# An attention and experts kernel: eight batches per pass of its loop, and another order within a batch

### What does this kernel compute?

```python
x = x + attention(layernorm(x), mask, ctx, Wq, Wk, Wv, Wo, gate)
x = x + experts(layernorm(x), router_w, w1, w2)

def attention(h, mask, adapter, Wq, Wk, Wv, Wo, gate):
    q, k, v = heads(h @ Wq), heads(h @ Wk), heads(h @ Wv)
    q, k = rope(q), rope(k)
    w = softmax(q @ k.T * inv_sqrt_d + mask)
    out = w @ v
    a_k, a_v = heads(adapter @ Wk), heads(adapter @ Wv)
    out = out + tanh(gate) * softmax(q @ a_k.T * inv_sqrt_d) @ a_v
    return out @ Wo
```

### What does the change do?

The loop takes eight batches per pass, three passes, and batches 28 and 29 stand behind it one by one. Within a step, on TensorE: the head stacks are made at units 6, 7, 8, 9, 10, 11, 13, 15 instead of 7 to 13 and 15; the scores of the next batch at units 8 to 14; the attention output's back transposes at units 7, 10, 14 instead of 6, 10, 14; the output's transposes at unit 2 instead of 0, h's transposes and the router a unit later; the values' projection of x ahead of the last adapter scores, and x's transposes ahead of the context's values' projection. ScalarE, VectorE and GpSimd take their parts in an order to match. No operation is added or left out.

```diff
--- before.py
+++ after.py
@@ -38,11 +38,14 @@
 GROUPS = NH // 4
 VW = HD + 1
 VC = 32
+LOOP = 8
 LB = 4
 SLOTS = 2 * T // P + NE - 1
 TAB = 16
 TERMS = ((0, 0), (0, 1), (1, 0))
-STACK_AT = (7, 8, 9, 10, 11, 12, 13, 15)
+STACK_AT = (6, 7, 8, 9, 10, 11, 13, 15)
+SCORES_AT = (8, 9, 10, 11, 12, 13, 14)
+BACK_AT = (7, 10, 14)
 
 
 class Batch:
@@ -256,9 +259,11 @@
         near(Batch(0, 1), (-2,))
         near(Batch(0, 2), ())
         near(Batch(0, 3), ())
-        with eng.Fori(0, NB // 2 - 3) as it:
-            near(Batch(it, 4), ())
-            near(Batch(it, 5), ())
+        with eng.Fori(0, (NB - 8) // LOOP) as it:
+            for k in range(LOOP):
+                near(Batch(it, 4 + k, LOOP), ())
+        near(Batch(0, NB - 4), ())
+        near(Batch(0, NB - 3), ())
         near(Batch(0, NB - 2), (2,))
         near(Batch(0, NB - 1), (1, 2))
         last(Batch(0, NB - 1))
@@ -399,24 +404,39 @@
             pool.wait_ge(x_hi.sem, x_hi.at(n))
             pool.tensor_tensor(xcs[:, 1, :], nat[:, :], xcs[:, 0, :], ALU.subtract).then_inc(x_lo.sem, 1)
 
-        def rotate(n, t, e1, e2, er, eh, el, high, rest):
-
-            pool.wait_ge(e1.sem, e1.at(n))
-            pool.wait_ge(e2.sem, e2.at(n))
-            pool.tensor_tensor(t[:, :], t[:, :], t2[:, :], ALU.add).then_inc(er.sem, 1)
-            pool.wait_ge(eh.sem, eh.at(n))
-            pool.wait_ge(er.sem, er.at(n))
-            pool.tensor_tensor(rest, twice(t), high, ALU.subtract).then_inc(el.sem, 1)
+        def q_sum(n):
+            pool.wait_ge(q_t1.sem, q_t1.at(n))
+            pool.wait_ge(q_t2.sem, q_t2.at(n))
+            pool.tensor_tensor(t1[:, :], t1[:, :], t2[:, :], ALU.add).then_inc(q_r.sem, 1)
+
+        def q_low(n):
+            pool.wait_ge(q_hi.sem, q_hi.at(n))
+            pool.wait_ge(q_r.sem, q_r.at(n))
+            pool.tensor_tensor(qs[:, :, 2:4, :], twice(t1), qs[:, :, 0:2, :], ALU.subtract).then_inc(q_lo.sem, 1)
+
+        def k_sum(n):
+            pool.wait_ge(k_t1.sem, k_t1.at(n))
+            pool.wait_ge(k_t2.sem, k_t2.at(n))
+            pool.tensor_tensor(t3[:, :], t3[:, :], t2[:, :], ALU.add).then_inc(k_r.sem, 1)
+
+        def k_low(n):
+            pool.wait_ge(k_hi.sem, k_hi.at(n))
+            pool.wait_ge(k_r.sem, k_r.at(n))
+            pool.tensor_tensor(ks[:, :, 1:4:2, :], twice(t3), ks[:, :, 0:4:2, :], ALU.subtract).then_inc(k_lo.sem, 1)
 
         def step(b, c, d, n, m):
+            if n:
+                q_sum(n)
+                q_low(n)
+            w_slice(b)
             if m:
                 stage_a(m)
             if n:
-                rotate(n, t1, q_t1, q_t2, q_r, q_hi, q_lo, qs[:, :, 0:2, :], qs[:, :, 2:4, :])
-                rotate(n, t3, k_t1, k_t2, k_r, k_hi, k_lo, ks[:, :, 0:4:2, :], ks[:, :, 1:4:2, :])
+                k_sum(n)
             if d:
                 norm_h(d)
-            w_slice(b)
+            if n:
+                k_low(n)
             if m:
                 x_low(m)
             if c:
@@ -583,34 +605,36 @@
                 out_hi(d)
             for u in range(2 * GROUPS):
                 exps(b, u)
-                if u == 0 and d:
-                    out_T(d)
+                if u == 1 and n:
+                    q_high(n)
                 if u == 2:
-                    if n:
-                        q_high(n)
+                    w_slice(b)
+                    if d:
+                        out_T(d)
+                if u == 3:
                     if c:
                         router_exp(c)
-                    w_slice(b)
-                if u == 3 and n:
-                    k_high(n)
+                    if n:
+                        k_high(n)
                 if u == 4 and n:
                     ak_high(n)
+                if u == 5 and d:
+                    h_high(d)
                 if u >= 5 and u % 4 == 1:
                     values_T(b, u // 4 - 1)
-                if u == 5 and d:
-                    h_high(d)
-                if u == 6 and d:
+                if u == 7 and d:
                     h_transposed(d)
                 if u == 9 and m:
                     x_high(m)
                 if n and u in STACK_AT:
                     stack_out(n, STACK_AT.index(u))
+            if n:
+                own_values(n)
             values_T(b, 3)
-            if n:
-                own_values(n)
-                adapter_values(n)
             if m:
                 x_turned(m)
+            if n:
+                adapter_values(n)
 
         def first(n):
             mask_hi(n)
@@ -892,17 +916,17 @@
             dve.wait_ge(f_step.sem, f_step.at(n, 4))
 
         def step(b, c, d, n, m):
+            if n:
+                ctx_lo(n)
+                mask_lo(n)
+                rotate_q(n)
+            if d:
+                out_low(d)
             if m:
                 stats_x(m)
-            if n:
-                ctx_lo(n)
-                mask_lo(n)
-            if d:
-                out_low(d)
             if c:
                 router_top(c)
             if n:
-                rotate_q(n)
                 rotate_k(n)
             if c:
                 router_weights(c)
@@ -913,9 +937,10 @@
                 router_rows(c)
             if d:
                 norm_h(d, n)
+            if n:
+                ak_low(n)
+            if d:
                 h_low(d)
-            if n:
-                ak_low(n)
             if m:
                 norm_x(m)
             normal(b, 0)
@@ -1182,40 +1207,41 @@
                 q(n)
             for u in range(2 * GROUPS):
                 scores_T(b, u)
-                if u >= 6 and u % 4 == 2:
-                    values_back(b, u // 4 - 1)
-                if u == 0 and d:
-                    out_turn(d)
+                if u in BACK_AT:
+                    values_back(b, BACK_AT.index(u))
                 if u == 2 and n:
                     k(n)
                 if u == 3 and d:
                     out_project(d)
                 if u == 4 and n:
                     ak(n)
-                if u == 6 and d:
+                if u == 7 and d:
                     h_turn(d)
-                if u == 7 and d:
+                if u == 8 and d:
                     router(d)
                 if n and u in STACK_AT:
                     stack(n, STACK_AT.index(u))
-                if n and u - 1 in STACK_AT:
-                    adapter_scores(n, STACK_AT.index(u - 1))
+                if n and u in SCORES_AT:
+                    adapter_scores(n, SCORES_AT.index(u))
                 if u:
                     values(b, u - 1)
+                if u == 2 and d:
+                    out_turn(d)
                 if u == 3 and c:
                     places(c, n)
-                if n and u - 1 in STACK_AT:
-                    own_scores(n, STACK_AT.index(u - 1))
-            if n:
+                if n and u in SCORES_AT:
+                    own_scores(n, SCORES_AT.index(u))
+            if n:
+                v(n)
                 adapter_scores(n, GROUPS - 1)
             values(b, 2 * GROUPS - 1)
             if n:
                 own_scores(n, GROUPS - 1)
-                v(n)
+            if m:
+                x_turn(m)
+            if n:
                 avp(n)
             values_back(b, 3)
-            if m:
-                x_turn(m)
             if n:
                 max_turn(n)
```

More of the change, by code:

```diff
@@ L607, in step @@
                     stack_out(n, STACK_AT.index(u))
-            values_T(b, 3)
             if n:
                 own_values(n)
-                adapter_values(n)
+            values_T(b, 3)
             if m:
                 x_turned(m)
+            if n:
+                adapter_values(n)
         def first(n):
@@ L894, in step @@
         def step(b, c, d, n, m):
-            if m:
-                stats_x(m)
             if n:
@@ L899, in step @@
                 mask_lo(n)
+                rotate_q(n)
             if d:
                 out_low(d)
+            if m:
+                stats_x(m)
             if c:
@@ L915, in step @@
                 norm_h(d, n)
-                h_low(d)
             if n:
                 ak_low(n)
+            if d:
+                h_low(d)
             if m:
```

### Where does the old version spend its time?

One profiled execution on the slowest core, in us unless ns is written; L12 is line 12 of the kernel. 1 busy time (PEld: TensorE's weight loads), 2 busy tenths in 40 slices (PEclk: granted clock), 3 DMA queues, 4 the chain that ended last, 5 costly groups with the idle time before them and its releaser, 6 DMA issues. The chain is left out here.

```text
span 2190.4 us, 54719 instructions
## 1 busy us (share of the span) xinstructions
PE 1922.5 (88%) x18697; PEld 1173.5 (54%) x18698; DVE 1374.4 (63%) x3621; ACT 1219.1 (56%) x2228; POOL 650.1 (30%) x667
## 2 busy tenths in 40 slices
PE   4998998989898888889898989898985599999997
PEld 2555555555555555555555555555553366666664
DVE  5667777768776767777776768786774333333332
ACT  4565665656665656566565666565663443443442
POOL 3123232222222222222232222222221344444443
PEclk8999999999999999999999999999997799999999
DMA  3001111111111111110111111111002344544443
GB/s 121 24 33 33 33 38 34 46 41 40 34 33 34 33 34 34 33 34 33 34 38 34 55 38 33 34 33 34 28 23 60 105 84 81 86 82 82 86 82 62
DMA packets 64001, 105.99 MB, mean 48 GB/s; under 512 B 19088, under 2 KB 23184, under 8 KB 63312
## 3 DMA queue, kind: packets, MB, share of 16 engines
q0 software_dynamic: 18144, 37.31, 9.7%
q1 hardware_dynamic: 45680, 65.96, 9.5%
HBM read 67.51 MB, written 35.72 MB: 47 GB/s over the span
## 5 line engine op out<-in xcount | busy, mean ns | idle before, releaser
L539 ACT ACTIVATE pr<-st 128x512 f32<-128x512 f32 x512 | 304.5, 595 | 263.7 <-PE st L1127 259.2
L1473 PE MATMUL y<-w1s,hgT 128*128 x1704 | 280.1, 315 | 4.7 <-ACT hgT L1387 4.7
L730 DVE TENSOR_REDUCE mx<-md 128x4 f32<-128x512 f32 x256 | 176.5, 689 | 81.7 <-PE md L1083 68.2
L1473 PEld LDWEIGHTS y<-w1s,hgT 128*128 128x128 f16 x1704 | 164.5, 98 | 96.5 <-issue 5.2
L1141 PE MATMUL av<-pr,vv 128*17 128x128 f32 x4096 | 212.5, 279 | 2.5 <-issue 1.9
L396 POOL TENSOR_TENSOR mv<-mv,mhalf 128x1 f32<-128x1 f32 x32 | 28.9, 904 | 593.2 <-DVE mv L663 576.5
L531 ACT ACTIVATE qz<-ma 64x256 f16<-64x256 f16 x512 | 191.5, 374 | 20.7 <-PE ma L1059 17.7
L1127 PE MATMUL st<-mT,hsel 96*128 96x128 bf16 x2048 | 201.4, 220 | 0.0
L1118 PE MATMUL st<-qz,kk 128*128 128x256 f16 x1024 | 197.8, 275 | 1.4 <-DVE mT L756 1.4
L735 DVE TENSOR_REDUCE mx<-md 128x4 f32<-128x512 f32 x256 | 176.9, 691 | 8.8
L1122 PE MATMUL st<-identr,mskp 128*128 128x512 f32 x512 | 181.8, 436 | 0.0
(11 more groups left out here) (209 smaller groups left out, 3904.5 us busy)
## 6 DMA issues: line engine op xcount, KB each, us to landing
wst<-in_w SPq DMA_DIRECT2D x32, 352.0 KB, 3.1
cin<-in_ctx SPq DMA_DIRECT2D x32, 256.0 KB, 3.7
xin<-in_x SPq DMA_DIRECT2D x32, 256.0 KB, 3.4
xres<-in_x SPq DMA_DIRECT2D x32, 256.0 KB, 3.4
out<-x SPq DMA_DIRECT2D x32, 256.0 KB, 3.6
h_pairs<-ohs SPq DMA_DIRECT2D x32, 256.0 KB, 2.1
msk<-in_mask SPq DMA_DIRECT2D x32, 64.0 KB, 3.3
lrow<-lists SPq DMA_DIRECT2D x71, 1.0 KB, 3.4
```

The source lines that it names most:

```text
L539: act.activation(pr[:, path, :, :], st[path][:, :, :], ACT.Exp).then_inc(p_ex.sem, 1)
L730: dve.tensor_reduce(mx[:, 1, 4 * g:4 * g + 4], sm[1][:, :, :], AX.X, ALU.max).then_inc(s_ad.sem, 1)
L1473: i = pe.matmul(y1[s.par][j][:, 0:F], hgT[:, s.par, a, c, :], w, start=(n == 0), stop=(n == 11))
```

### What were the times without the change?

| | before |
|---|---|
| time, median of 3 runs | 2189.59 us (2188.41 to 2192.52) |
| the profiled execution | 2192.12 us, span 2190.4 us |
| PE busy | 1922.5 us (88%) |
| DVE busy | 1374.4 us (63%) |
| ACT busy | 1219.1 us (56%) |
| POOL busy | 650.1 us (30%) |
| mean granted TensorE clock | 0.968 |

### What did the forecast say?

TensorE was taken to set the attention phase's pace, about 49 us per batch. Gains and losses of 42 + 50 - 22 - 2 = 68 us, off 2189.6, gave about 2122 us, 8 in 10 between 2095 and 2150.

### What happened to the run time?

The edit saved 2.5% of the run time.

| | before | after |
|---|---|---|
| time, median | 2189.0 us | 2134.4 us (2133.7 to 2136.33) |
| ratio to before | | 0.9747, 95% interval 0.9733 to 0.9761 |
| span of the profiled execution | 2190.4 us | 2131.9 us |
| mean granted TensorE clock | 0.968 | 0.975 |

The kernel is 55 us faster, 2.5%. The forecast was 2122 us.

The account below looks back on a forecast made before the run.

Parts of the forecast that it names:

- The loop's turns: At the attention loop's turns: each costs TensorE about 4.2 us extra; thirteen turns become three, ten fewer gain 42 us.
- The order within a batch: TensorE's new order in each attention batch: 50 us of covered waits, less 22 and 2 us for new waits.
- The waits taken away: TensorE's waits for last stack's keys, x's transposes and h: 33 + 15 + 15 us, counted 60, less 10 reappearing elsewhere.
- The output's transposes at unit 2: Before the output's projection: TensorE waits about 0.8 us per batch on ScalarE's copy, a loss of some 22 us.
- The stacks a unit sooner: At the head stacks: TensorE may also wait for the context keys' low part, a few us, 2 in the sum.
- The way to the other side: Within long passes: TensorE pauses for instructions, with new waits of some 2 us per batch, about 2200 us; slower given 0.04.

### Why was the prediction right, and which of its terms were mis-sized?

The kernel takes 2134.4 us, 54.6 us less than before; 2122 us was forecast, in a range of 2095 to 2150 us. The main cause is the longer loop, whose ten fewer turns give some 43 us by themselves. The order within a batch adds the rest, and only beside the longer loop.

**The loop's turns (forecast 42 us): right, and the main cause.** Thirteen passes of two batches became three of eight. The forecast read from two turns that each costs about 4.2 us and that ten fewer would give 42 us. With the longer loop alone, the order within a batch as before, the kernel took 2150.89 us, 0.9801 of before, some 43 us less. In the trace of before 12 turns cost 4.5 us each, 54 us; after, two cost 7.3 us each, 14.6 us. The count was off by one on both sides: passes that follow each other make one turn fewer than there are passes, so 12 became 2, still ten fewer. And that two turns left would be dearer than before was not foreseen.

**What a turn is made of.** TensorE stands still before q's first matmuls, does four, stands still again for some 2 us, and does the other eight at half clock: after, idle 2.71 us, then 2.29 us, then the granted clock is 0.50 (1.2 GHz) and eight matmuls take 3.59 us, where all twelve take 2.75 us at full clock inside a pass (granted clock 1.00). The Trainium skill, "TensorE: Matmul & The Clock Gate", part 1, names these two rates, 1.2 GHz for an array that has been idle and 2.4 GHz for a busy one; the windows of this trace agree, with a granted clock of 0.50 after the pauses and 1.00 inside a pass. The Trainium skill, "Advanced Engine Details and Errata", Control Flow Timing, gives about 108 ns for a compare and branch; a turn of 3.0 to 7.5 us in these runs is not that instruction's price. Nothing that the profile shows is waited for in the pauses; that they are the fetching of instructions was not tested. In the kernel with the longer loop alone one such pause, of 3.41 us, stands in the straight part ahead of the loop.

**The order within a batch (forecast 50 - 22 - 2 = 26 us): the right sign only beside the longer loop.** With the new order and two batches per pass as before, the kernel took 2207.75 us, 1.0063 of before. Inside a pass the new order takes 48.3 us a batch against 48.96, but a turn costs 7.3 us against 4.5. Before, TensorE waited 1.0 us for x's transposes ahead of q in every batch, and a turn's first pause partly ran beside that wait. With the wait gone nothing hides it, and the first pause itself is longer, 2.7 to 3.2 us in place of 1.6 to 2.1. A run bears this out: the whole change with only the end of a batch as before (the context's values ahead of x's transposes) has the wait back, and its two turns cost 3.0 and 3.1 us, with pauses of 1.75 and 1.75 us at one of them and no loss of clock. What runs behind the turn counts too: with the longer loop and the new end but the old middle, a turn costs 5.2 to 5.4 us, since it covers 1.5 us of waits for VectorE later in the batch. The forecast added the two changes as if they were independent. The loop alone gives some 43 us, the order alone costs some 14, and both together give 55: that is 26 us more than their sum, about ten turns times the 2.8 us that a turn is dearer. Why the pause itself grew, and why the clock fell in one case and not in the other, stays open.

**The waits taken away (forecast 60 us, less 10 that reappear): under-sized on both sides.** The waits for the last stack's keys, x's transposes, h's low part and h's transposes went from 113.2 to 12.6 us, 101 us and not 60. The forecast counted 26 of the 32 batches, left h's transposes out (8.0 us before), and took 15 us for x's transposes where its row has 29.6; of the 37.7 us of the whole trace 15.5 belong to nine turns, 6.5 of them beyond the 1.0 us of every batch. The waits for the maxima and for exp rose from 34.8 to 68.0 us, 33 us and not 10.

**The output's transposes at unit 2 (forecast -22 us): right.** Only one unit's scores lie between them and the projection, ScalarE's copy takes 1.02 us, and TensorE waits some 0.7 us in each batch, 22.9 us in all against 1.1 before.

**The stacks a unit sooner (forecast "a few us", 2 in the sum): the step that failed.** TensorE's first stack of the next batch needs the context keys' low part, which VectorE writes. At unit 6 TensorE waits 37.6 us for it in all, against 2.6 before. With only the stacks put back to units 7 to 13 and 15 the kernel took 2098.62 us, 36 us less than with the whole change; the wait vanished but for one of 3.7 us, and the one for the maxima fell from 50.9 to 36.9 us. So this part of the change brought no gain at all and cost 1.2 us a batch. That the whole order still came near its forecast (18 us inside the passes for 26) is luck: some 40 us more of waits went than were counted, and some 55 us more came back. The timeline of the kernel after shows why the low part is late (start us, us, engine, line, op, idle before):

```profile
1011.68 2.13 POOL L425 TENSOR_TENSOR ks<-t,ks 128x1024 f16<-128x1024 f32 x1
1011.88 1.96 DVE L913 CAST posi<-place 128x2 int32<-128x2 f32 x1
1012.57 1.02 ACT L519 ACTIVATE aks<-ma 128x1024 f16<-128x1024 f32 x1 [1.66 <-PE ma L1045]
...
1013.93 0.55 DVE L824 TENSOR_SCALAR nat<-x,mv 128x512 f32<-128x512 f32 x1
...
1014.39 1.28 DVE L721 SCALAR_TENSOR_TENSOR aks<-ma,aks 128x512 f16<-128x512 f32 x2
...
1015.93 0.27 PE L1084 MATMUL ma<-ident,qs 128*128 128x128 f16 x2 [1.12 <-DVE aks L721]
```

ScalarE has the high part done at 1013.59. VectorE is by then in a cast of two elements per partition that takes 1.96 us and ends with GpSimd's subtraction (1013.84 and 1013.81), then does h's normalization, and only then the low part, until 1015.67. Of TensorE's 1.12 us of wait, 0.80 us (1013.59 to 1014.39) go to the end of the cast and the normalization. The other engines' chain, and not TensorE, sets when the first stack can be made, and a stack sooner in TensorE's stream is only a stop in it.

**The two ends of the order do not add.** In the long loop, the new end of a batch alone (v ahead of the last scores, x's transposes ahead of the context's values) gave 2125.73 us, and all of the new order but this end gave 2202.36 us, more than the 2150.89 us with neither. With the old middle (the units of stacks, scores and transposes as before), the end takes 2.3 us of wait away and gains 0.85 us, because VectorE's chain for h becomes the next to be waited for (0.6 us a batch before, 1.6 then). The new middle takes that wait away, and then the end is worth 2.5 us a batch. The kernel with the longer loop and the new end but the old middle (2125.73 us) is no slower than the whole change: the gain of the new middle was used up by the sooner stacks in it. Without the sooner stacks the change takes 2098.62 us, the fastest measured, 47.1 us a batch.

**The way to the other side (pauses inside the long passes, about 2200 us): did not come.** Before, TensorE's pauses in which nothing shown is waited for are 32.0 us in 16; after, 9.2 us in four, all at the two turns.

### What carries over to other kernels?

Price a turn of the loop from the trace, as the period with a turn less the period without, and count turns; here 4.5 us each, or 7.3 us once the wait that ran beside it had gone, so do the two changes together. When a reorder covers a wait, look up what the next wait in the same stretch is on the other engines' streams: 101 us of waits went here, 90 us came back. Before a consumer is put earlier, read when its last input is written; if that is later than the new place, the move is a stop in the stream and nothing else (36 us here, for one line).

### What did the runs show of the hardware?

- A turn of the loop can halve TensorE's clock after it: granted clock 0.50 from 1049.70 to 1055 us, after two pauses of 2.71 and 2.29 us in 6.3 us, and the same in the new order with short passes (0.50, eight matmuls in 3.59 us, after pauses of 2.72 and 2.17 us). It does not always: with the end of a batch as before, pauses of 1.75 and 1.75 us left it at 1.00 (eight matmuls in 1.90 us).
- The cost of a turn went with the order within a batch more than with the length of the body: 7.3 us with two and with eight batches in the new order; in the old 4.5 us in the mean of 12 turns with two, and 4.8 and 5.8 us with eight; with eight batches and only the new end 5.2 and 5.4 us, and with all but the new end 3.0 and 3.1 us.
- Tiny VectorE operations stretch beside GpSimd's large ones (after; start us, us, engine, line, op):

```profile
1002.26 2.13 POOL L415 TENSOR_TENSOR qs<-t,qs 128x1024 f16<-128x1024 f32 x1 [1.17 <-ACT qs L534]
...
1002.36 2.06 DVE L848 TENSOR_TENSOR key<-key,iota 128x8 f32<-128x8 f32 x1
```

  The sum of 128x8 elements (L848) takes 0.17 us where it runs alone and 2.06 us here, and ends 0.03 us behind GpSimd's subtraction. The cast of 128x2 elements (L913) takes 0.17 us at least and 1.96 us in the median of 31; in the kernel before the median was 1.55 us. The Trainium skill, "SBUF — State Buffer", "SBUF: two separate sides", says that the two engines share a pair of ports, and that a GpSimd instruction, or a VectorE one in a two-port mode or with two inputs in SBUF (the last only against GpSimd's reads), holds the pair to its end while the other blocks. The sum with its two inputs in SBUF agrees with that; whether the cast runs in a two-port mode no trace here shows, but its end 0.03 us behind GpSimd's is of the same kind. The new order puts more such pairs side by side: VectorE's busy time rose from 1374.4 to 1452.3 us with the same 3621 instructions, and only to 1388.8 us with the longer loop alone. Two lines of the router's choice more than account for it: the sum (L848) went from 10.7 to 62.0 us in all, and the next one (L851) from 5.3 to 39.1 us.
